# A semaphore wait between consecutive VectorE pair products and additions in a recommender tower (CIN and MLP)

## The diff under test

One instruction after another gets a `link`, that is, a semaphore wait between it and the next one: in `products` each of the 24 products of runs of a tile waits for the instruction ahead of it; in `add_cross` the additions within both orders do (46 new links); in `inner` the additions of lines 470 and 478 and those of line 482 are linked (68 new links for both halves), while line 473 and line 478 still run behind each other without one. No operation, operand or order changes.

```diff
@@ products
                 last = nc.vector.tensor_tensor(PT[:, :, sq + a:sq + b], e[:, :, a:b], e[:, :, a:b], ALU.mult)
                 for n in range(max(a, 1), b):
+                    link(last)
                     last = nc.vector.tensor_tensor(PT[:, :, base + off(n):base + off(n) + n], e[:, :, 0:n],
                                                    e[:, :, n:n + 1].to_broadcast([P, NG, n]), ALU.mult)
@@ add_cross
-                        nc.vector.tensor_tensor(a, a, xa, ALU.add)
+                        link(nc.vector.tensor_tensor(a, a, xa, ALU.add))
                         last = nc.vector.tensor_tensor(b, b, xb, ALU.add)
-                    if order == 0:
-                        link(last)
+                        if order == 0 or n < HF - 1:
+                            link(last)
@@ inner
                         last = nc.vector.tensor_tensor(PS[:, n, 0:n, 0:n], run_n, run_n.rearrange("p y x -> p x y"),
                                                        ALU.add)
+                        link(last)
...
-                        nc.vector.tensor_tensor(vp[:, n, sq:sq + n], D[:, j0 + n, base + sq:base + sq + n],
-                                                Df[:, first:first + (n - 1) * (ND + 1) + 1:ND + 1], ALU.add)
-                    link(last)
+                        link(nc.vector.tensor_tensor(vp[:, n, sq:sq + n], D[:, j0 + n, base + sq:base + sq + n],
+                                                     Df[:, first:first + (n - 1) * (ND + 1) + 1:ND + 1], ALU.add))
                     for n in range(1, HF - 1):
-                        nc.vector.tensor_tensor(vp[:, n + 1:, off(n):off(n) + n],
-                                                D[:, j0 + n + 1:j0 + HF, base + off(n):base + off(n) + n],
-                                                PS[:, n + 1:, n, 0:n], ALU.add)
+                        link(nc.vector.tensor_tensor(vp[:, n + 1:, off(n):off(n) + n],
+                                                     D[:, j0 + n + 1:j0 + HF, base + off(n):base + off(n) + n],
+                                                     PS[:, n + 1:, n, 0:n], ALU.add))
```

## The program it belongs to

```python
e = jnp.stack([tbl_0[ids[:, 0]], ..., tbl_25[ids[:, 25]]], axis=1)      # 512 x 26 x 32
def _cin_layer(x_prev, x0, W, b):
    return jnp.einsum('bik,bjk,hij->bhk', x_prev, x0, W) + b[None, :, None]
x1 = _cin_layer(e, e, W1, b1)            # 128 x 26 x 26 weights
x2 = _cin_layer(x1, e, W2, b2)           # 128 x 128 x 26 weights
z = jnp.sum(jnp.concatenate([x1, x2], axis=1), axis=-1)
h = jnp.concatenate([z, dense_ctx], axis=1)
h = jnp.maximum(h @ W_top1 + b_top1, 0.0)
h = jnp.maximum(h @ W_top2 + b_top2, 0.0)
y = h @ W_top3
```

## Where the time went without the edit

| what | before |
|---|---|
| median time, us | 185.22 |
| the profiled execution: its time / its span, us | 185.4 / 183.6 |
| TensorE busy, us | 147.4 (80%) |
| GpSimd busy, us | 117.8 (64%), 114.8 of it in 104 gathers, mean 1104 ns |
| VectorE busy, us | 92.5 (50%) |
| idle of VectorE before its transposes, ended by a gather, us | 50.3 |
| ScalarE busy, us | 79.5 (43%) |
| chain that ended last | GpSimd 59%, TensorE 17%, issue 17% |
| granted TensorE clock, mean | 0.926 |
| gathers of 1.5 us or more on that chain, start / length, us | 25.31 / 3.64; 58.88 / 1.66; 64.81 / 1.97; 135.22 / 3.14; and two among the rows below |
| VectorE: pair products of tile 0 / `add_cross` / `inner` / first transpose of tile 1, start, us | 24.03 / 44.32 / 54.89 / 66.61 |

### One profiled run, no edit

One profiled execution on the slowest core, in us unless ns is written; L12 is line 12 of the kernel. 1 busy time (PEld: TensorE's weight loads), 2 busy tenths in 40 slices (PEclk: granted clock), 3 DMA queues, 4 the chain that ended last, 5 costly groups with the idle time before them and its releaser, 6 DMA issues.

```text
span 183.6 us, 3136 instructions
## 1 busy us (share of the span) xinstructions
PE 147.4 (80%) x1141; PEld 137.4 (75%) x1141; DVE 92.5 (50%) x397; ACT 79.5 (43%) x173; POOL 117.8 (64%) x114
## 2 busy tenths in 40 slices
PE   2799799108999957084999988899994399999994
PEld 0339799108998956084999988699994398999993
DVE  6669891749999960479301922930190447000030
ACT  2346799202669024323167424456540406671001
POOL 4778788777998887877777778778787740013000
PEclk9999999855999999858699999999999759999999
DMA  5861010010012110000012221001221100013000
GB/s 113 359 236 33 13 14 7 14 14 15 4 30 44 30 29 12 14 14 14 14 16 48 45 39 20 12 13 29 41 45 31 14 11 0 4 27 56 13 0 2
DMA packets 9515, 6.85 MB, mean 37 GB/s; under 512 B 4465, under 2 KB 8680, under 8 KB 9372
## 3 DMA queue, kind: packets, MB, share of 16 engines
q1 hardware_dynamic: 5868, 4.81, 9.8%
q0 software_dynamic: 3456, 1.80, 6.5%
q10 hardware_dynamic: 176, 0.03, 0.1%
HBM read 4.93 MB, written 0.00 MB: 27 GB/s over the span
## 4 chain that ended last, share of the span: by engine, by line
POOL 59%; PE 17%; issue 17%; DMA 3%; ACT 2%; DVE 1%; ACTq 0%
POOL E L294 59%; PE bank L687 7%; PE bank L696 3%; PE bank L730 2%; PE bank L733 2%; ACT BD L558 2%; DMA E<-in_tbl_dram,idx 1%; DMA idx<-in_ids_dram 1%; PE bank L705 1%; PE bank L742 1%; PE bank L750 1%; PE bank L719 1%; DVE PT L375 0%; ACT late L588 0%; ACT late L579 0%
## 5 line engine op out<-in xcount | busy, mean ns | idle before, releaser
L294 POOL DMA_INDIRECT E<-in_tbl_dram,idx x104 | 114.8, 1104 | 33.3 <-issue 31.4
L687 PE MATMUL bank<-BD,PT 128*105 128x104 f32 (+1 forms) x512 | 50.3, 261 | 11.3 <-DVE BD L381 8.9
L687 PEld LDWEIGHTS bank<-BD,PT 128*105 128x105 f32 (+1 forms) x512 | 49.5, 177 | 12.3 <-issue 12.3
L375 DVE STREAM_TRANSPOSE PT<-E 128x416 f32<-128x416 f32 (+3 forms) x16 | 8.3, 534 | 50.4 <-DMA E<-in_tbl_dram,idx 50.3
L558 ACT COPY BD<-PT 32x416 f32<-32x416 f32 (+2 forms) x36 | 15.4, 427 | 31.4 <-DVE PT L375 31.1
L395 DVE TENSOR_TENSOR PT<-PT 128x32 f32<-128x32 f32 (+5 forms) x96 | 28.7, 368 | 0.0
L573 ACT COPY CA<-bank 105x416 f32<-105x416 f32 x32 | 16.2, 506 | 26.3 <-PE bank L687 26.0
L419 DVE TENSOR_TENSOR late<-bank,hd 128x128 f32<-128x128 f32 x16 | 4.5, 289 | 29.5 <-PE bank L733 29.4
L573 ACT COPY CB<-bank 104x416 f32<-104x416 f32 x32 | 16.3, 508 | 7.0 <-PE bank L687 7.0
L730 PE MATMUL bank<-late,wt 128*128 128x128 f32 x32 | 8.5, 426 | 9.4 <-ACT late L579 9.4
L730 PEld LDWEIGHTS bank<-late,wt 128*128 128x128 f32 x32 | 7.8, 327 | 9.7 <-issue 6.7
(11 more groups left out here) (69 smaller groups left out, 155.3 us busy)
## 6 DMA issues: line engine op xcount, KB each, us to landing
CA<-in_L_rec_W_dram SPq DMA_DIRECT2D x1, 1664.0 KB, 7.6
E<-in_tbl_dram,idx POOLq DMA_INDIRECT x104, 2.4
wt<-in_W_top_dram SPq DMA_DIRECT2D x2, 512.0 KB
G<-CA SPq DMA_DIRECT2D x20, 32.5 KB
w<-in_L_rec_W_dram SPq DMA_DIRECT2D x1, 338.0 KB, 8.4
CA<-CA SPq DMA_DIRECT2D x4, 40.0 KB
G<-CB SPq DMA_DIRECT2D x6, 26.0 KB
CB<-CB SPq DMA_DIRECT2D x4, 37.5 KB
```

The costliest lines, as they stand in the source:

```text
L294: pool.indirect_dma_start(out=E[:, t, f, :], out_offset=None, in_=x[f"tbl_{f}"][:, :], in_offset=bass.IndirectOffsetOnAxis(ap=idx[:, t, f: ...
L375: nc.vector.transpose(e[:, :, a:b].rearrange("p g f -> p f g"), E[:, t, lo:hi, :]).then_inc(e_ok, 1)
L687: last = nc.tensor.matmul(to, PT[:, g, lo:lo + m], BD[t % 2][:, g, :].rearrange("p (q j) -> p q j", q=Q), start=True, stop=True)
```

## Forecast, written ahead of the run

The prediction took GpSimd's gathers as the bound up to 141 us, with TensorE ending the chain, and the bound then moving to VectorE's additions. 4 - 2.8 - 0.8 - 1.8, near -1.5 us, gave 183.7 us, range 179.5 to 188.5.

## Measured

Run time went up by 1.8%.

The changed kernel takes 186.98 us, the median of ten runs (185.98 to 189.49), beside 185.51 us (181.78 to 188.76) for the kernel before in the same comparison. Without the runs that were slow for their kernel (more than 1.5% above its fastest), the ratio is 1.018, with a 95% interval of 1.013 to 1.024; the medians of all runs differ by 0.8%. So the change makes the kernel slower, by 1 to 2%. The profiled execution took 188.07 us (span 186.3), 1.1 us more than the median run; that of the kernel before took 185.4 us (span 183.6).

What follows compares the result with a forecast made beforehand.

Steps and rivals of the forecast that it cites:

- the forecast's own sum: TensorE: moments of tile 1 some 4 us later, then 2.8, 0.8 and 1.8 us won back, near -1.5 us.
- the gathers: GpSimd: breaks between VectorE's additions let each gather through at about 1 us; tile 1's come about 12 us earlier, tile 3's 14.
- the price of a link: VectorE's additions over D: a link costs about 0.11 us, so 114 links make 12.6 us.
- the forecast's own terms: VectorE in tile 0: linked products add 0.7 us, earlier gathers take back 2.7 us.
- The way to a slower kernel: GpSimd holds VectorE up in turn: link 0.15 us or more, additions 5 us later still, 190 us; slower by over 2%: 0.12.
- the way from `inner` to the moments of tile 1: TensorE: layer 1 of tile 0 starts near 84 us instead of 78.64, moments of tile 1 some 4 us later.
- what is won back: TensorE behind the moments of tile 1: stop of 2.8 us, slow matmuls 0.8 us, transfer waits 1.8 us go.
- the stop ahead of layer 1 of tile 2: TensorE: its 2.83 us stop there goes, as the gathers no longer hold it.
- slow matmuls behind it: TensorE behind the stop ahead of layer 1 of tile 2: about 0.8 us of slower matmuls go.
- waits for small transfers: TensorE: perhaps half of the 3.6 us that it waits for small transfers goes, counted as 1.8 us.

## Afterwards

### Why the prediction was wrong

The forecast was a change of about -1.5 us, to 183.7 us: the gathers would be set free, VectorE's additions over D would become as much longer as to use that up, and TensorE would win back more in the later tiles than it lost in tile 0. The measured time, 186.98 us, lies inside the forecast range of 179.5 to 188.5, but the sign was wrong: by the forecast's own sum the delay of TensorE goes from 4 us at the moments of tile 1 down to -1.5 at the end, and in the profiled executions it went from 6.4 to 2.7. So the delay was sized 2.4 us too small, and 1.7 us too much was counted as won back; either of the two alone would have turned the sign.

**The main cause of the measured outcome:** the links make the additions over D, which TensorE waits for in tile 0, 14.7 us longer, where the gathers held there had some 9 us to give back. 68 of the new links stand in `inner`, the last of these additions, and make it 8.8 us longer (11.7 to 20.6 us), while it had held no gather for long (none over 2 us). TensorE stands at the end of it for 8.40 us instead of 1.64. Without the links of `inner`, and with all the others, the kernel took 177.39 us (ratio 0.966 to the kernel before) instead of 186.98 (1.018). The links in `add_cross` also make their block longer, by 5.9 us, but free two gathers that were held 4.3 and 5.3 us: with links in the products alone the kernel took 180.54 us, with those in `add_cross` as well 177.39. Without the links of `add_cross`, and with all the others, it took 180.89 us (0.985), and with those of both blocks but none in the products 186.22 (1.017).

**Right: the gathers.** The forecast read from one row, a gather that ended 0.8 us behind the only break in VectorE's additions, that breaks would free them, by about 12 us in tile 1 and 14 in tile 3. The measured gains are 11.8 and 13.0 us (73.34 to 61.51 and 141.15 to 128.19). With four new breaks in `add_cross` instead of 46 no gather there took over 1.28 us, but for one behind the last of them (1.94 us), and one ended 0.8 us behind the break that it met; with none new two gathers took 4.9 and 4.3 us. So a held gather gets on at a break. A break is not the only thing that frees one: the second held gather of the kernel before (4.29 us) ended 0.8 us behind the first addition of `inner`, one column wide, where there is no break, and the unlinked additions of `inner`, more than half of them at most 12 columns wide, mostly held none. What lets a gather through there was not tested. The wider additions of `add_cross`, with both inputs in SBUF, held gathers, which take their indices from SBUF, for up to 5.30 us; the longest addition in that time takes 0.43 us, so a string of instructions held the gather, not one. That it waited for ports, no run here shows directly. The Trainium skill, in SBUF — State Buffer, § Who interferes with whom, says that a VectorE instruction with two SBUF inputs contends with a GpSimd instruction that reads SBUF. These runs agree with that. The Trainium skill also says there that a probe showed `tensor_tensor` not stalling DMA. That does not hold for these gathers.

**Mis-sized: the price of a link.** The forecast took 0.11 us from the smallest additions. Measured, 114 links made the two blocks 14.7 us longer, 0.13 us each instead of 0.11, 2.1 us more in all: 13 columns went from 0.10 to 0.22 us from start to start, 156 from 0.34 to 0.47. The start of the additions also came only 1.4 us earlier, where the forecast's own terms (2.7 back from the gathers, 0.7 for the products) made it 2.0. So the first transpose of tile 1 came at 79.96 us instead of the 77 forecast. The way to a slower kernel that the forecast named, a link of 0.15 us or more because GpSimd holds VectorE up in turn, did not come about. The Trainium skill, in VectorE: DVE Perf Modes, § The DRAIN you can't avoid, reports copies that took as long with a semaphore after each as with one after the last. These additions don't agree: 13 columns take 0.10 us without and 0.22 with one.

**Mis-sized: the way from `inner` to the moments of tile 1.** The forecast let TensorE's layer 1 of tile 0 start at 84 us; it started at 87.69. Besides the 3 us of VectorE, TensorE came out of its stop of 8.40 us at the lower of its two clocks (1.2 of 2.4 GHz): the granted clock was 0.50 of full speed from 80.3 to 85.0 us, and the two groups of ten matmuls behind the stop took 2.49 and 2.34 us instead of 1.35 each. Only the first of them stands ahead of the block-diagonal copies by ScalarE that layer 1 waits for: these began 2.95 us behind its start instead of 2.01 (83.23 behind 80.28 us; before, 68.89 behind 66.88), so the clock cost 0.9 us here. The moments of tile 1 started 6.4 us late instead of 4.

**Failed: what is won back.** The forecast counted on 5.4 us behind the moments of tile 1: 2.8 for the stop ahead of layer 1 of tile 2, 0.8 for slow matmuls behind it, and 1.8 for waits for small transfers. 3.7 us came: 1.5 up to layer 1 of tile 1, 2.0 from there to layer 1 of tile 2, and 0.2 behind it. The stop went, as forecast. The waits for the small transfers stayed at 1.6 us for `CB` and 2.0 for `G`, as before, though the gathers came 12 to 13 us earlier. The chain of waits of the kernel after shows what they are in tile 2: from 130.94 us on, behind a copy by ScalarE, SyncE issues one transfer behind the other for 14.5 us, up to the one that TensorE's `final_g` waits for. Before, the same issues took just as long, from 126.11 us on. The end of that chain (start us, length us, what):

```profile
138.09 0.86 SPq L273
...
139.00 0.73 SPq L273
139.77 0.78 SPq L273
...
144.57 2.18 DMA G<-CB
...
146.79 2.50 PE bank L720 x10
```

The lower clock came back too in the profiled execution, without the stop of 2.83 us: it was 0.50 from 147 to 153 us, and the group at line 720 took 2.50 us there instead of 1.38. It need not come: with the links in the additions over D alone that group took 1.38 us at full clock, behind the same stop of 1.04 us. Not forecast, 1.5 us were won in tile 1, where 16 matmuls of layer 2 had run at the lower clock before (3.53 us, after 2.07).

**Not taken: the cost by parts.** The forecast summed the links of both blocks, 12.6 us, against the gathers of all. By parts it would have shown that `inner` had only 1.7 us of held gathers to give back (1.66 and 1.97 us instead of 0.95) at a price of 7.5 us by its own count.

### What to carry to other kernels

A wait between two VectorE instructions costs their overlap and a short gap, here 0.13 us each (0.08 and 0.04 for additions of 13 columns); where a string of such instructions holds up GpSimd, a break in every few of them can buy nearly the same relief as one behind each. Weigh each block by itself, what is held in it against the links it would take, and count the delay where the block is what another engine waits for. Before counting a wait as won back, look at the chain for what really ends it.

### What the runs showed of the hardware

An unbroken string of `tensor_tensor` additions on VectorE held a gather that GpSimd was issuing for up to 5.30 us, against 0.94 us undisturbed; at a break, even one of 0.03 us, it got on and ended 0.8 us later. Without a break, one of 4.29 us ended 0.8 us behind the first addition of one column. The hold depends on more than the instructions: the same 12 products of 3.5 us held a gather 3.64 and 3.14 us in tiles 0 and 3 of the kernel before and none in tiles 1 and 2, and in the kernel with links in the additions alone they held one in tile 2 and none in tile 0. What decides it stays open.
